# Mixture-of-experts tail: the table of the late tiles built in one piece ahead of tile 4, and down product 5 placed before the first late tile

## The diff under test

The early part now takes in all of tile 5, and `run_tiles` starts from tile 6 on TensorE, VectorE and ScalarE. On VectorE `main_table_start` stands before the product of tile 3, `expert_of(MAIN)` is taken out of `main_table_end` and stands behind that product, and `main_table_end` stands before the product of tile 4. On TensorE down product 5 stands before the wait for the table.

```diff
@@ scalar, b == B + 1 and k == 3
                         silu_tile(4, 0)
+                        silu_tile(5, 1)
+                        gxT_tile(6, 0)
...
-            run_tiles(act, tile_step, EARLY - 1)
+            run_tiles(act, tile_step, EARLY)
@@ vector
             def main_table_end():
-                expert_of(MAIN)
                 tiles_passed(MAIN, passed_tiles[:, :])
...
+                        main_table_start()
                         hid_tile(3, 3)
+                        expert_of(MAIN)
                         y_tile(2, 2)
                         up_weights(5, 1)
-                        main_table_start()
+                        main_table_end()
                         hid_tile(4, 0)
                         y_tile(3, 3)
-                        main_table_end()
+                        hid_tile(5, 1)
                         up_weights(6, 0)
+                        y_tile(4, 0)
+                        up_weights(7, 1)
...
-            run_tiles(dve, tile_step, EARLY - 1)
+            run_tiles(dve, tile_step, EARLY)
@@ tensor
+            down_tile(5, 1)
             pe.wait_ge(table_ready, 1)
             gx_tile(6, 2)
-            run_tiles(pe, tile_step, EARLY - 1)
+            up_tile(6, 0)
+            gx_tile(7, 3)
+            run_tiles(pe, tile_step, EARLY)
```

## The program it belongs to

```python
h = _L0_tok_ref(x)                                              # 256 rows of the image
h = jnp.concatenate([h, _L0_txt_ref(L0_txt_weight, x_txt)], axis=1)
h = h + _L0_attn_ref(_layernorm(h), Wq, bq, Wk, bk, Wv, bv, Wo, bo, pos_bias)   # 16 heads, windows of 128
# FFN, on x = _layernorm(h), N = 16*333 tokens, D = 256, H = 512
scores = softmax(x @ gate_w.T);  top_scores, sel = top_k(scores, 2)
x_sorted = x[tok_sorted]                                        # tokens grouped by expert
hid = silu(ragged_dot(x_sorted, w1, counts)) * ragged_dot(x_sorted, w3, counts)
y = ragged_dot(hid, w2, counts)
h = h + zeros.at[tok_sorted].add(y * scores_sorted[:, None])
```

## Where the time went without the edit

| | |
|---|---|
| time, median of 3 | 1237.48 us |
| profiled execution: its own time | 1235.95 us |
| profiled execution: span | 1233.8 us |
| TensorE (PE) busy | 1146.1 us, 93% |
| VectorE (DVE) busy | 837.9 us, 68% |
| ScalarE (ACT) busy | 707.0 us, 57% |
| GpSimd (POOL) busy | 595.6 us, 48% |
| mean granted clock of TensorE | 0.987 of full speed |
| load of a tile, issue to landing | 2.1 us median, x91 |

### Profiler output for the unedited kernel

The page is one execution under the profiler, slowest core; times in us unless marked ns, Lnnn a source line. Parts: engine busy times, 40 slices in busy tenths (PEclk is TensorE's granted clock), DMA queues, the critical chain, the costliest instruction groups (busy, mean ns, idle before and its releaser), DMA issues.

```text
span 1233.8 us, 34479 instructions
## 1 busy us (share of the span) xinstructions
PE 1146.1 (93%) x10510; PEld 944.6 (77%) x10511; DVE 837.9 (68%) x4279; ACT 707.0 (57%) x1979; POOL 595.6 (48%) x751
## 2 busy tenths in 40 slices
PE   2499999999999999999998798999999999999995
PEld 1366766676667667666766698999999999999995
DVE  3488899899989899989888774444444444444442
ACT  1399999999999999999999721111111111111110
POOL 7655656765676567656653362223232332323232
PEclk9799999999999999999999998999999999999998
DMA  4654446554554355434535332232333323233332
GB/s 134 180 162 122 139 136 188 142 147 131 153 144 114 96 151 147 111 99 129 148 99 173 112 101 45 47 47 47 48 47 50 47 47 47 47 47 49 49 47 30
DMA packets 98394, 123.31 MB, mean 100 GB/s; under 512 B 15544, under 2 KB 87416, under 8 KB 95192
## 3 DMA queue, kind: packets, MB, share of 16 engines
q1 hardware_dynamic: 75880, 89.96, 26.7%
q0 software_dynamic: 18576, 24.47, 12.0%
q10 hardware_dynamic: 3808, 7.34, 1.9%
HBM read 69.35 MB, written 46.07 MB: 94 GB/s over the span
## 4 chain that ended last, share of the span: by engine, by line
PE 70%; DVE 7%; ACT 7%; POOL 7%; issue 4%; SPq 2%; DMA 1%; ACTq 0%; POOLq 0%; DVEq 0%
PE t_bank L1197 13%; PE s_bank L1197 13%; PE o_bank L1212 13%; PE m_bank L1245 7%; PE t_bank L1284 6%; PE o_bank L1300 5%; ACT probs L741 4%; PE s_bank L1273 4%; DVE probs L980 3%; PE m_bank L1239 3%; PE m_bank L1397 2%; PE m_bank L1186 2%; PE o_bank L1259 1%; PE o_bank L1409 1%; ACT probsT L734 1%
## 5 line engine op out<-in xcount | busy, mean ns | idle before, releaser
L741 ACT ACTIVATE probs<-probs,neg_max 128x128 f32<-128x128 f32 x1280 | 402.4, 398 | 2.1 <-DVE neg_max L980 2.1
L980 DVE CUSTOM_DVE_ANT_0 probs<-s_bank,nbias 128x128 f32<-128x128 f32 x1280 | 293.4, 284 | 56.6 <-PE s_bank L1273 51.2
L699 ACT ACTIVATE v_all<-s_bank 128x512 f32<-128x512 f32 x91 | 54.4, 598 | 284.5 <-PE s_bank L1197 284.4
L1284 PE MATMUL t_bank<-ident,probs 128*128 128x128 f32 x1280 | 194.1, 274 | 0.2 <-ACT probs L741 0.2
L1212 PE MATMUL o_bank<-stacks,v_all 128*128 x728 | 172.7, 381 | 0.6 <-issue 0.5
L537 POOL DMA_INDIRECT out_dram<-wq_sb,nbias x46 | 75.0, 1629 | 176.5 <-DVE wq_sb L924 159.4
L734 ACT ACTIVATE probsT<-t_bank 128x512 f32<-128x512 f32 x240 | 142.0, 592 | 31.1 <-PE t_bank L1284 28.7
L537 POOL DMA_INDIRECT out_dram<-wk_sb,nbias x45 | 74.9, 1663 | 170.8 <-DVE wk_sb L924 161.9
L1212 PEld LDWEIGHTS o_bank<-stacks,v_all 128*128 128x128 f32 x728 | 131.6, 191 | 15.8 <-issue 1.7
L930 DVE TENSOR_TENSOR v_all<-v_all,t_bank 128x512 f32<-128x512 f32 x91 | 62.5, 687 | 119.0 <-PE t_bank L1197 119.0
L1300 PE MATMUL o_bank<-probsT,v_all 128*32 128x128 f32 x2560 | 136.3, 285 | 7.1 <-ACT probsT L734 4.0
(11 more groups left out here) (169 smaller groups left out, 1988.2 us busy)
## 6 DMA issues: line engine op xcount, KB each, us to landing
stacks<-qk_parts SPq DMA_DIRECT2D x192, 166.5 KB
qk_parts<-parts_flat SPq DMA_DIRECT2D x192, 83.2 KB
nbias<-expert_slots SPq DMA_DIRECT2D x91, 129.0 KB, 2.1
w_sb<-in_L_ffn_w_dram ACTq DMA_DIRECT2D x14, 512.0 KB, 3.8
v_all<-v_all SPq DMA_DIRECT2D x64, 96.0 KB
x_here<-in_x_dram SPq DMA_DIRECT2D x16, 256.0 KB
out_dram<-h_res SPq DMA_DIRECT2D x16, 256.0 KB
stacks<-in_L_ffn_w_dram SPq DMA_DIRECT2D x8, 512.0 KB, 6.0
```

What stands on the lines that cost most here:

```text
L741: ins = act.activation(seg, seg, ACT.Exp, bias=neg_max[:, r, i:i + 1], scale=-1.0)
L980: ins = dve.tensor_tensor_reduce(probs[:, r, i * WIN:(i + 1) * WIN], s_bank[:, k % 2, i * WIN:(i + 1) * WIN], nbias[:, h, :], 1.0, BIG, AL ...
L1284: mm = pe.transpose(t_bank[:, (k - 3) % 2, i * WIN:(i + 1) * WIN], probs[:, r, i * WIN:(i + 1) * WIN], ident[:, :])
```

## Measured

The changed kernel took 1231.74 us, the median of 6 runs (1230.80 to 1232.20), beside 1237.11 us for the kernel before, also the median of 6. The medians differ by 5.4 us. The profiled execution took 1232.20 us, its span is 1230.4 us.

The account below looks back on a forecast made before the run. TensorE was taken to bound the kernel, with one hole; an earlier transpose, down product 5 in the hole and full clock bring up 7 from 754.09 to 749.8 us: 1237.5 - 4.3 = 1233.2 us, range 1231.0 to 1236.6.

Parts of the forecast that it names:

- the start of the sum: the time of the kernel before, taken as 1237.5 us, from which the gain of 4.3 us was subtracted.
- What bounds the kernel here: around the change TensorE sets the time, working almost without a break except for one hole of 3.5 us.
- The load of tile 6: table ready near 738 us, so the scatters end this load's wait and the transpose starts near 743.7, 1.1 us won.
- Down product 5 would run straight behind down product 4: on TensorE, in the former hole, from 741.3 to 743.2 us (1.89 us), its operands ready by 740.4.
- The idling would be 0.5 us and the clock would stay: TensorE's hole ahead of the transpose of tile 6 shrinks from 3.5 to 0.5 us; full clock expected to stay.
- Up 7 would start 4.3 us sooner: the up product of tile 7 on TensorE starts near 749.8 us against 754.09; the gain reaches the end.
- the transpose of tile 7 and the wait for its copy: on TensorE between the up products of tiles 6 and 7: 0.35 us plus about 0.8 us of waiting.
- from the transpose of tile 6 to its up product: on TensorE, with the copy by ScalarE between: 1.1 us as before, from 743.7 to 744.8 us.
- 3.8 us for the up product: the up product of tile 6 on TensorE at full clock: two halves of 1.9 us, ending at 748.6.
- Delayed scalings of tiles 2 and 3 would have slack: y 2 and y 3 on VectorE can come later, since their adds wait for one another on GpSimd anyway.
- the strongest way to a slower kernel: late y 2 and y 3 delay loads of tiles 7 and 8, TensorE idles, clock falls: some 1240 us; slower 0.05.

## Review

### Why the prediction was right

The main cause of the measured 4.8 us is that TensorE no longer stands idle for 3.5 us between the early tiles and the first late one: the hole is 0.9 us, since down product 5 fills it. This gives its gain twice. The clock does not fall, which is worth 2.75 us: the kernel before with seven useless matmuls in the hole started the up product of tile 7 that much sooner and measured 2.8 us faster (1.5 to 4.2). And the work in the hole is useful, so it is missing later, which is worth 1.1 us and not the whole 1.89 us of a down product, as the up product of tile 7 now waits for its copy where down product 5 stood. With down product 5 in front but the table as late as before, 3.9 us of the 4.75 us that the trace shows were there already, and 3.3 us (2.2 to 4.5) of time. The early table adds the last 0.8 us. Without down product 5 in the hole it is worth 2.0 us in its trace, as it then also shortens the half-clock stretch.

In time, 1233.2 us were forecast and 1231.74 us measured, inside the range of 1231.0 to 1236.6 us and near its lower end. Of the 1.5 us between them 0.4 us are the start of the sum, 1237.48 us beside the 1237.11 us that six runs gave.

Point by point. Down product 4 starts 1.62 us later in the trace after, through work ahead of the change; "on the clock of the first trace" means that these 1.62 us are taken off.

- What bounds the kernel here: TensorE, with one hole. Right. From the up product of tile 7 to the end both traces need nearly the same, 479.7 and 479.4 us, so what was gained ahead of it stayed.
- The load of tile 6 would wait for the scatters alone once the table is early, at a gain of 1.1 us. Right in kind: SyncE's wait for the table, 1.1 us before, is gone. The table was estimated near 738 us on the clock of the first trace, and its last cast ends at 737.7 on that clock. In size 0.88 us: the load of tile 6 was issued 1.3 us earlier against down product 4, but took 2.6 us from issue to transpose where it took 2.2. The kernel with the early table alone shows nearly the same, 2.7, the kernels with the late table (down 5 in front, or seven idle matmuls) 2.1 and 2.2. In the two slower cases the add of tile 3 is issued within 2 us ahead of the load, otherwise over 3 us ahead; that it is the add that slows the load was only argued, no run separates it.
- Down product 5 would run straight behind down product 4, its operands ready at 740.4 us. Right: the hidden row is finished at 740.4 on the clock of the first trace, and the two products stand in one row of 3.62 us.
- The idling would be 0.5 us and the clock would stay. The hole is 0.91 us, as the transpose came 0.2 us later than thought and the down product ended 0.2 us sooner; the granted clock is 1.00 throughout. The Trainium skill, TensorE: Matmul & The Clock Gate, Part 1, says that the array's clock is gated between 1.2 and 2.4 GHz by how busy the engine has lately been; the traces agree, with 0.50 behind the hole of 3.5 us and 1.00 behind holes of 0.9 and 0.5 us.
- Up 7 would start 4.3 us sooner. It started 4.75 us sooner. The terms that were too large are the small ones: 1.15 us for the transpose of tile 7 and the wait for its copy (0.85 measured), 1.1 us from the transpose of tile 6 to its up product (0.88, since the 1.13 us read from the kernel before held a transpose that already ran at the low clock, 0.66 us against 0.41), and 3.8 us for the up product (3.68). They outweigh the transpose's 0.2 us.
- Delayed scalings of tiles 2 and 3 would have slack. Nearly right: they come 2.3 us later, the add of tile 2 starts only 0.2 us later, that of tile 3 0.5 us later, now waiting 1.4 us for its scaling. No load of a later tile held TensorE up, so the strongest way to a slower kernel did not open. Its price of some 1240 us was too low by its own terms: two waits of 3 to 4 us and twice 2.5 us for the clock, on top of 1233.2 us, make 1244 to 1246 us.

Two expectations of the experiments missed. With the early table alone the low clock was expected to cost the up product of tile 6 2.5 us, as before, or nothing; it cost 1.6 us. With 14 idle matmuls instead of seven the kernel showed nearly nothing (ratio 0.9993, interval 0.9984 to 1.0001): they took 6.2 us, where the hole is 3.5 us long, as one fp32 matmul of 256 columns shows as two instructions, 0.22 us apart. The Trainium skill, FP8 and Floating Point Precision, TensorE Precision Notes, states that true FP32 takes 4 passes through the array; 4 x 256 columns at 2.4 GHz give an estimate of 0.43 us for one, and the trace, with 6.2 us for 14 of them, 0.44 us each, agrees.

### What to carry to other kernels

Where TensorE is the limit, price a hole at its length and at the half-clock stretch behind it: here 3.5 us of idling cost another 2.5 us in the next product and 0.25 us around the transpose. Look for ready work that the program order keeps behind the wait, and put it in front; moving up whatever ends the wait is worth only the distance to the next condition, here about 1 us to the scatters, beside what it does for the clock. Read durations for the sum from rows at the clock that you expect, as a transpose behind a hole can itself be slow (0.66 us behind the hole of 3.51 us, 0.41 us behind the shorter ones).

### What the runs showed of the hardware

- With the early table alone TensorE stood idle for 2.66 us, and the clock was still 1.00 at the end of that hole and through the transpose of 0.41 us behind it. It fell as the up product started, 3.6 us after down product 4 had ended. No run separates the hole from the transpose and the wait for its copy behind it. The three windows from 744 to 753 us read 0.79, 0.65 and 1.00, where in the kernel before, with its hole of 3.51 us, they read 0.57, 0.50 and 0.79; there the clock fell 3.1 us after down product 4 had ended. Holes of 1.4 us and less left it at 1.00.
- Useless matmuls can pay. Seven of them, 3.18 us of work on constants, made the kernel 2.8 us faster (1.5 to 4.2) with nothing else changed.
- The same tile load took 2.1 to 2.2 us from issue to transpose in three traces and 2.6 to 2.7 us in the two in which it was issued closer behind an indirect add (1.7 and 1.8 us, otherwise 3.5 us and more).
